# The last tile of a mixture of experts summed by ScalarE and POOL in place of VectorE

### What does this kernel compute?

```
x = x + attention(layernorm(x))
probs = softmax(layernorm(x) @ gate_w.T)
topk_probs, topk_idx = top_k(probs, 2)
all_out[t, e] = relu(xn[t] @ w1[e] + b1[e]) @ w2[e] + b2[e]      # 128 -> 512 -> 128
y[t] = sum over k of topk_probs[t, k] * all_out[t, topk_idx[t, k]]
out = x + y
```

### Which lines change?

VectorE leaves out the last two of its 64 summing operations, those of tile 31. ScalarE, after it has issued its two read-backs, waits for tile 31's rows and multiplies each of the two by the token's weight, in place. POOL, after its last scatter, adds the first and then the second to `x_all`. SyncE waits for POOL's second addition before it stores tile 31.

```diff
--- before.py
+++ after.py
@@ -284,6 +284,7 @@
         wperm, consts, const_step = sem("wperm"), sem("consts"), sem("const_step")
         slots_set, rows_cleared, zeros_set = sem("slots_set"), sem("rows_cleared"), sem("zeros_set")
         ln = sem("ln")
+        weighed, last_combined = sem("weighed"), sem("last_combined")
         var_done, std_done, mean_done = sem("var_done"), sem("std_done"), sem("mean_done")
         xn_ready, xT_ready, xT_copied = sem("xn_ready"), sem("xT_ready"), sem("xT_copied")
         q_ready, q_first, q_rest, q_second, qsplit_done = (
@@ -500,7 +501,10 @@
             for b in range(stored, BATCH - 1):
                 store_out(b)
             for t in range(TILES - CH, TILES):
-                sp.wait_ge(combined, t + 1)
+                if t < TILES - 1:
+                    sp.wait_ge(combined, t + 1)
+                else:
+                    sp.wait_ge(last_combined, 2)
                 sp.dma_start(o_v[BATCH - 1, :, t - TILES + CH, :], x_all[:, t, :]).then_inc(out_done, 16)
             sp.wait_ge(out_done, 16 * (BATCH - 1 + CH))
 
@@ -734,6 +738,15 @@
                     scatter(BATCH - 2, SCATTERS6[i])
                 if i in SCATTERS:
                     scatter(BATCH - 1, SCATTERS[i])
+
+            xt = x_all[:, TILES - 1, :]
+            pool.wait_ge(combined, (BATCH - 1) * CH)
+            pool.wait_ge(x2_done, 2 * BATCH)
+            pool.wait_ge(weighed, 1)
+            pool.tensor_tensor(xt, xt, yg[BATCH - 1][:, CH - 1, 0, :], ALU.add).then_inc(last_combined, 1)
+            pool.wait_ge(weighed, 2)
+            pool.wait_ge(last_combined, 1)
+            pool.tensor_tensor(xt, xt, yg[BATCH - 1][:, CH - 1, 1, :], ALU.add).then_inc(last_combined, 1)
 
 
         @block.scalar
@@ -957,6 +970,11 @@
                 if i == TAIL["exps"]:
                     exp_logits()
             last_results(act, CH // 2)
+            act.wait_ge(combined, (BATCH - 1) * CH)
+            act.wait_ge(tile_loaded[CH - 1], 16)
+            for k in range(TOPK):
+                y = yg[BATCH - 1][:, CH - 1, k, :]
+                act.activation(y, y, ACT.Identity, bias=zeros[:, 0:1], scale=wgt[:, k, TILES - 1:TILES]).then_inc(weighed, 1)
 
 
         @block.tensor
@@ -1910,7 +1928,7 @@
                 for _ in range(SUMS.get(i, 0)):
                     combine(summed)
                     summed += 1
-            for n in range(summed, TILES * TOPK):
+            for n in range(summed, (TILES - 1) * TOPK):
                 combine(n)
 
 
```

### What does the profiler show before the change?

The page is one execution under the profiler, slowest core; times in us unless marked ns, Lnnn a source line. Parts: engine busy times, 40 slices in busy tenths (PEclk is TensorE's granted clock), DMA queues, the critical chain, the costliest instruction groups (busy, mean ns, idle before and its releaser), DMA issues.

```text
span 498.7 us, 14399 instructions
## 1 busy us (share of the span) xinstructions
PE 461.0 (92%) x4154; PEld 325.4 (65%) x4155; DVE 403.3 (81%) x1483; ACT 360.7 (72%) x782; POOL 307.0 (62%) x607
## 2 busy tenths in 40 slices
PE   7778999999999999999999999998999899999991
PEld 3354656555566456555655655646999899999990
DVE  5887887998898888898899898886777775557886
ACT  7576776776868777767786876877777677777770
POOL 5636447538668668677866666672676775545452
PEclk9999999999999999999999999999999999999997
DMA  8424223223333233324323322672233432226654
GB/s 231 158 76 134 77 87 107 78 84 96 92 113 95 84 104 92 106 81 125 105 69 115 114 88 93 173 239 51 68 90 83 104 97 76 70 71 194 190 167 128
DMA packets 49453, 54.92 MB, mean 110 GB/s; under 512 B 6563, under 2 KB 41553, under 8 KB 49376
## 3 DMA queue, kind: packets, MB, share of 16 engines
q1 hardware_dynamic: 44704, 45.08, 31.1%
q0 software_dynamic: 4320, 8.47, 5.1%
q10 hardware_dynamic: 352, 0.46, 0.4%
HBM read 34.96 MB, written 17.90 MB: 106 GB/s over the span
## 4 chain that ended last, share of the span: by engine, by line
PE 54%; DVE 24%; issue 6%; POOL 5%; DMA 4%; ACT 3%; SPq 2%; DVEq 0%; ACTq 0%; POOLq 0%
PE psO L1088 12%; PE psT L1263 8%; PE psS L1051 7%; DVE maxs L1418 7%; DVE psS L1415 6%; PE psM L1274 5%; PE psT L1064 5%; PE psO L1274 5%; PE psS L1263 2%; DMA xs_t<-sorted_x 2%; POOL PT L610 2%; PE psM L1098 2%; ACT PT L846 1%; PE psS L1253 1%; PE psO L1106 1%
## 5 line engine op out<-in xcount | busy, mean ns | idle before, releaser
L846 ACT ACTIVATE PT<-psT 128x512 f32<-128x512 f32 x320 | 172.4, 597 | 70.2 <-PE psO L1088 45.7
L1415 DVE CUSTOM_DVE_ANT_0 psS<-mask_row,psS 128x512 f32<-128x512 bf16 (+1 forms) x232 | 142.8, 625 | 33.5 <-PE psS L1051 33.3
L1051 PE MATMUL psS<-Ks,Qs 96*128 96x128 bf16 (+3 forms) x512 | 130.3, 302 | 10.2 <-DVE maxs L1418 7.8
L1064 PE MATMUL psT<-Qs,Ks 108*128 108x384 bf16 (+3 forms) x512 | 109.0, 300 | 4.2 <-ACT PT L846 2.1
L610 POOL TENSOR_SCALAR_AFFINE_SELECT PT<-PT 128x512 f32<-128x512 f32 x124 | 76.6, 634 | 52.6 <-ACT PT L846 52.1
L726 POOL DMA_INDIRECT token_y<-Qs,y_row x71 | 69.7, 982 | 55.3 <-DVE Qs L1811 43.0
L1051 PEld LDWEIGHTS psS<-Ks,Qs 96*128 96x128 bf16 x512 | 50.0, 98 | 50.7 <-DVE maxs L1418 25.2
L641 POOL DMA_INDIRECT sorted_x<-xn,place x64 | 64.2, 1003 | 29.6 <-issue 11.3
L1418 DVE TENSOR_REDUCE maxs<-psS 128x2 f32<-128x512 f32 (+3 forms) x120 | 75.7, 670 | 3.1 <-PE psS L1054 2.1
L1088 PE MATMUL psO<-PT,Vs 128*32 128x512 f32 (+3 forms) x1024 | 75.9, 436 | 0.0
L1064 PEld LDWEIGHTS psT<-Qs,Ks 108*128 108x128 bf16 x512 | 44.0, 97 | 31.5 <-ACT PT L846 10.8
(11 more groups left out here) (264 smaller groups left out, 741.5 us busy)
## 6 DMA issues: line engine op xcount, KB each, us to landing
Ks<-k_parts SPq DMA_DIRECT2D x95, 96.0 KB
Qs<-q_parts SPq DMA_DIRECT2D x95, 96.0 KB
xs_t<-sorted_x SPq DMA_DIRECT2D x71, 65.0 KB
w_sb<-in_L_ffn_w SPq DMA_DIRECT2D x16, 256.0 KB
k_parts<-kparts SPq DMA_DIRECT2D x8, 384.0 KB, 2.5
q_parts<-qparts SPq DMA_DIRECT2D x8, 384.0 KB, 3.5
x_all<-in_L_attn_x SPq DMA_DIRECT2D x8, 256.0 KB, 4.8
v_all<-token_y SPq DMA_DIRECT2D x4, 512.0 KB, 4.1
```

What stands on the lines that cost most here:

```text
L846: act.activation(PT[:, n * T:(n + 1) * T], psT[:, bank, :], ACT.Exp).then_inc(prob_done[bank], 1)
L1051: last = pe.matmul(psS[:, bank, c0:c0 + n], Qs[0:QK_ROWS, g, h, j * P:n], Ks[0:QK_ROWS, g, h, 0:n], start=True, stop=alone)
L1064: last = pe.matmul(psT[:, bank, c0:c0 + T - i * P], Ks[0:ST_ROWS, g, h, i * P:(i + 1) * P], Qs[0:ST_ROWS, g, h, i * P:T], start=True, stop ...
L1415: dve.tensor_tensor_reduce(src, mask_row[:, (CH - 1 - j) * P:], src, 1.0, NEG, ALU.add, ALU.max, maxs[:, par, j, h:h + 1]).then_inc(scores ...
```

### What were the times without the change?

| what | value |
| --- | --- |
| time, median of 3 runs | 500.53 us (499.05 to 508.93) |
| profiled execution, its own time | 500.42 us |
| profiled execution, span | 498.7 us |
| PE busy | 461.0 us (92%) |
| DVE busy | 403.3 us (81%) |
| ACT busy | 360.7 us (72%) |
| POOL busy | 307.0 us (62%) |

### What happened to the run time?

Slower: a run takes 1.6% more time than it did.

| | before | after |
| --- | --- | --- |
| time, median of 4 runs each | 501.25 us | 508.65 us (507.19 to 510.73) |
| profiled execution, its own time | 500.42 us | 510.73 us |
| profiled execution, span | 498.7 us | 508.9 us |

The ratio is 1.0163, with a 95% interval of 1.0128 to 1.0198: 1.6% slower. This ratio leaves out one run of the kernel before, of 508.93 us, as disturbed, and the ratios further down leave out such runs too, while medians and ranges count every run.

The account below looks back on a forecast made before the run. Only the span's last few microseconds could move, bound by tile 31's last sum and the 2.0 us store behind it. Taking 0.2 us off 500.5 gave 500.3 us, range 498.9 to 502.0.

Parts of the forecast that it names:

- The last tile is ready at 496.70, and 2.0 us of store follow to the span's end: End of the kernel before: VectorE's last sum, begun at 496.35, takes 0.35 us; the store then ends the span at 498.7.
- the store behind it keeps its 2.0 us: End of the changed kernel: tile 31's store, behind POOL's second addition, still takes 2.0 us.
- The additions done 0.2 to 0.3 us before VectorE would have been: Tile 31's end: landing near 494.8, weighed by about 495.8, POOL's estimated 0.45 us additions ending near 496.4, against 496.70.
- The way to the slower side: POOL's additions at 0.8 us each, or waiting for VectorE's memory accesses, end at 497.0: 500.8 us; no chance of its own.
- The rest of the kernel is unchanged: Everything ahead of the span's last few microseconds stays as it was, so only 0.2 us comes off 500.5.

Follow-up runs that it names:

- the changed kernel with the early drain: The changed kernel with a second DRAIN on POOL, right behind its last scatter and ahead of its two additions: 504.0 us, ratio 1.0034 to the kernel before.

### Why was the prediction wrong?

The prediction was 500.3 us, in a range of 498.9 to 502.0, and the changed kernel took 508.65: 1.6% slower, which is within the 2% that had a chance of 0.98, but the other way and far outside the range.

The main cause is POOL's DRAIN at the exit of the program, an instruction that the profile does not count as busy. It ends 7.8 us after POOL's last operation when POOL has issued its 135 indirect DMAs. In the kernel before, that operation was the last scatter, and the drain ran from 488.95 to 498.0, beside the read-backs, sums and stores, half a microsecond ahead of SyncE. The change put two additions behind the last scatter that had to wait for the read-back and ScalarE, so the drain ran from 500.38 to 508.7 while SyncE had drained at 502.6. This is shown from three sides. The kernel before with nothing but a wait on POOL until the sums were done kept the engines in the program to 505.2 us, 6.5 us behind SyncE's drain, at a ratio of 1.0119 (1.0005 to 1.0234) to the kernel before. The changed kernel without the drain stood at 1.0013 (0.9967 to 1.0059). With VectorE adding in POOL's place the drain was hidden and the ratio 0.9981 (0.9944 to 1.0018).

Point by point:

- "The last tile is ready at 496.70, and 2.0 us of store follow to the span's end": true of the kernel before, whose span that was. The step that failed is its carrying over, "the store behind it keeps its 2.0 us", taken as the way to the end of the span. The store did keep its time (SyncE drained at 502.6, 1.7 us behind the last addition), but it no longer ended the span: from POOL's last addition to the end it was 508.94 - 500.86 = 8.08 us. POOL's drain was put at nothing. I had read which engine did the last counted work, not when each engine's drain at the exit was over. The kernel before's DRAIN row of 9,045 ns on POOL was there to be read by asking for the exit's line.
- The additions done 0.2 to 0.3 us before VectorE would have been: missed, on the small scale. Counted from the first read-back's issue, POOL ended at 500.86 - 495.51 = 5.35 us, VectorE before at 496.70 - 491.41 = 5.29. ScalarE's two weighings took 0.88 us together where 0.98 was reckoned, and POOL's additions 0.45 us each, as estimated; but tile 31 landed at 3.55 us where 3.4 was reckoned, and the handovers took 0.1 to 0.2 us each. With VectorE adding in 0.29 us each the end came at 502.90 - 497.92 = 4.98 us; so the weighing on ScalarE was worth 0.3 us, and POOL's part gave it back.
- The way to the slower side was named as slow additions or contention for memory, at 500.8 us: neither was the cause. The additions took 0.45 us each, but VectorE's last operation overlapped the first of them for 0.08 us only, so contention was hardly tried there. It was seen in two other kernels, with a drain in the middle of the scatters, where the two ran at the same time: POOL's addition took 0.61 us in one, VectorE's operation 0.65 in place of 0.35 in the other. That is one run each, and no run tests its cause; it is far below 6 us.
- "The rest of the kernel is unchanged": in work, yes. In the profiled execution TensorE ran 17 us near the start at 1.2 GHz, and the first read-back came 4.1 us late. That is not the change's doing as far as the runs tell: such stretches, of 3.4 to 23.9 us, were in the profiled executions of all six kernels run as experiments, that with a ratio of 0.9981 among them, and the kernel before ranged from 499.04 to 509.72 over 25 runs. They probably make up the 2 us by which the measured 1.6% exceeds the 6.2 us that were lost at the end. No run tests this by itself, but it fits the clocks: the changed kernel's spans were 505.4, 506.8, 506.9 and 508.9 us at mean granted clocks of 0.981, 0.975, 0.972 and 0.969, and the kernel before with nothing but the wait on POOL spanned 505.2 us at 0.981. The range of 3.1 us was too narrow even for an unchanged kernel, which three earlier runs from 499.05 to 508.93 should have told.

The Trainium skill says in "Perfetto Trace Analysis", section "Sequencer-only Instruction (DRAIN, etc)", that the profiler's start of such an instruction is when its semaphores are satisfied, so that its duration is execution and no wait for others. The trace agrees: where nothing but a wait for VectorE's last sum stood in front of POOL's drain, that sum ended at 496.92, and the drain's row starts at 497.1 and lasts 7,827 ns, so the wait is not in it. In "VectorE: DVE Perf Modes", section "The DRAIN you can't avoid", the Trainium skill gives about 12 ns for the drains of the launch code, on all five engines. Whoever takes that size for the drains at the exit of this program goes wrong: SyncE's took 7 ns, POOL's behind 135 indirect DMAs 7,827 to 9,045 ns.

### What carries over to other kernels?

An engine that is idle at the end is not free: before work is put behind an engine's last operation, read when each engine's drain at the exit is over and how long it takes, also where the profile counts it as no busy time. In the kernel before, POOL's drain was over half a microsecond ahead of SyncE's, so by this trace no more than that could be won at the end without POOL finishing earlier too.

An engine that has issued indirect DMAs should do its last work early. If it cannot, a drain can be put in front of that work: here it left a kernel 1.7 us over the kernel before (not clear of noise; 2.5 us by the profile's end), where the drain left to the exit cost 6. A drain in the middle of the scatters shortened the exit's, but stretched the scatters by 2 to 9 us; the two places that were tried had too little slack. Leaving the exit's drain out took the 6 us away, but no run asked what that drain protects. A gain of 0.3 us on the last chain of waits is far below what a change of the exit's order can cost.

### What did the runs show of the hardware that was not expected?

- POOL's drain lasted 7.8 us beyond its last operation after 135 indirect DMAs, whether POOL had been busy or idle, and though all of them had landed 5 us before in the changed kernel (the last at 495.36, the drain from 500.38). After none it took 0.07 us, after 8 0.7, after 25 2.1. After 110 it took 9.1 and after 127 7.2 us, which the number does not explain.
- TensorE's granted clock was at 1.2 GHz for 17 us (27.3 to 44.3 us) in the changed kernel, for 3.4 us in the kernel with a wait on POOL, for 23.9 us with VectorE adding, and not at all near the start in the kernel before, though these programs are the same there. The row of POOL that starts at 57.86 us in the kernel before started at 62.61, 57.79 and 64.50 us in the three. The length alone does not set the delay: the changed kernel with the early drain had 17.1 us at the half clock too, and the one without the exit's drain 23.9 us too, and that row came at 61.50 and 65.16 us.
- Where VectorE's last operation and POOL's first addition ran at the same time, one of them was longer: POOL's 0.61 us in place of 0.45 in one execution, VectorE's 0.65 us in place of 0.35 in another.
